# A two-layer attention and mixture-of-experts kernel: four banks for turned rows, another order in four stages

## The chip, the cores and the metric

One core of a Trainium2 chip runs the whole kernel in one launch. The engines are TensorE (PE, matrix products and transposes), VectorE (DVE), ScalarE (ACT), GpSimd (POOL) and SyncE (SP, which here issues DMAs). The metric is the device time of one execution in microseconds, as a median of runs. TensorE has two clock levels, 1.2 and 2.4 GHz; the profile tells which was granted.

## The reference

The input x has 8 x 256 tokens of 512 numbers. Two layers, each an attention and a feed-forward part, are added to it:

```python
x = x + wkv(time_decay, time_first, layernorm(x), ctx)       # a scan over 256 steps
x = x + latent_moe(layernorm(x))    # shared part + 16 latent experts, 8 chosen by each token
x = x + heads(layernorm(x), ctx)    # the third part, below
x = x + routed_moe(layernorm(x))    # 2 shared experts + 16 routed ones, 2 chosen by each token

def latent_moe(x):                  # xl: 128 numbers a token, w: 16 gates a token
    for e in range(16):
        acc += w[:, e:e+1] * ((xl @ rw1[e].T * relu(xl @ rwg[e].T)**2) @ rw2[e].T)
    return shared + acc @ Wup.T

def heads(x, ctx):                  # 4 heads of 128; K and V are the same product
    Q, K = x_head @ Wh, ctx_head @ Wh;  V = K
    A = max(abs(sum_over_batch(Q K^T / sqrt(128) * decay_mask)), 1)
    O = A @ V;  Y = (O - mean) / sqrt(var + 1e-3) * gamma + beta
    return (relu(x @ wg) * Y) @ wo
```

Weights and inputs are float32.

## The kernel before

Every product of float32 numbers is made of two float32r parts, a high part (the number rounded, written by ACT, DVE or POOL) and a low part (the number less its high part). `product` (line 58) issues three matmuls: high x high, high x low, low x high. So each value that PE reads has a copy and a subtraction on other engines before it, and these stand between two products of PE.

Tokens are in 16 tiles of 128, or 4 groups (g) of 512. The kernel is a row of stages, each a block of five instruction streams, one for each engine, in the order in which the code writes them; streams meet by semaphores. Between two blocks all engines wait for each other. There is no planner: the order of a stage is the order of the calls in its functions `_(pool)`, `_(act)`, `_(dve)`, `_(pe)` and `_(sp)`.

- Mix stage (`mix_stage`): the scan, the shared part and the gates of the latent experts. The change doesn't touch it.
- Expert stage (`latent_moe_stage`): 16 experts x 8 halves (a half, m, is one token group and one half of the hidden numbers). For a half n, PE makes a gate product and an up product (`up`); ACT takes relu and square (L865, L870), DVE multiplies with the up bank (`prod`, L907), POOL multiplies by the gates of the tokens (`hid`, L840), ACT rounds that (`hi`, L858, two halves later), DVE subtracts (`lo`, L898), and PE adds into the accumulators (`down`, four halves later). In half 5 of each expert DVE also makes the low part of the next expert's weights (L894), and POOL waits for it ahead of its own work; in the last expert these are the query stage's weights (L1016).
- Query stage (`query_stage`): for each group PE makes the sums with the expert output (`sums`, two row banks), DVE adds them and norms the rows, PE transposes them (`turns`, two turn banks, a high part by ACT and a low part by DVE for each), and makes eight outputs of the group before: queries of four heads (3 matmuls each) and four gate parts (12 matmuls each). Six outputs stand ahead of the turns, two behind.
- Attention stage (`attention_stage`): for each head h ACT and DVE split the context, PE makes keys (`make_keys`), ACT copies them and DVE splits them, PE transposes the keys as values into two banks, makes scores (48 matmuls over 8 batches, two parts t), the keys of the next head, and four outputs. DVE's `attention` makes high and low parts of the mask product.
- Output stage (`output_stage`): a norm over the head outputs, group by group (`norms`), transposed by PE, scaled by ACT, multiplied by the gate parts on DVE (`gate`), split, and multiplied with the output weights. Those weights are loaded at its start, split by ACT and POOL. `Norm` holds the norm's tiles: statistics on DVE, a power on POOL, rows on DVE.
- Route stage (`route_stage`): the router's normed rows are transposed (`x_turns`), split (`high_x` on ACT, `low_x` on DVE), multiplied with the router weights (`logits_part`), transposed back (`turn_logits`), and DVE chooses two experts (`best`, `members`) and plans 47 slots of 128 token places; meanwhile PE does the shared experts (`up_part`, `down_part`). Then a loop over the slots, in which PE is busy without a pause, and the rest of the shared experts.

## Time and profile before

| | |
|---|---|
| median of 3 runs | 1052.8 us (1052.72 to 1053.55) |
| profiled execution | 1054.51 us, of which the span is 1052.8 us |
| busy PE / DVE / ACT / POOL | 87% / 67% / 47% / 34% of the span |
| expert stage | some 216 to 490 us |
| query, attention, output stage | up to some 583, 666 and 736 us |
| route stage up to the slots' loop, then the loop | up to some 806, then 992 us |

The span runs from the first to the last instruction. The share of PE that is missing stands at the borders of stages, and in the mix stage. A row of the timeline gives start, duration, engine, line, operation, tile written and tiles read, and in brackets how long the engine stood idle before it and what ended that.

### The profile page before, as it was taken

The numbers are of one execution on the slowest core, as the hardware profiler recorded it, in microseconds if no ns is written. First come the engines' busy times: TensorE is split into PE (matmuls) and PEld (weight loads), VectorE is DVE, ScalarE is ACT, GpSimd is POOL, SyncE is SP. The second block draws the span as 40 slices with busy tenths as digits, with TensorE's granted clock in tenths as the row PEclk, the third lists the DMA queues.
The fourth block names the chain that finished last, engine by engine and source line by source line (L and its number), as shares of the span: only waits on it lengthen the run. The fifth ranks groups of instructions, "written<-read, shape, count | busy, mean of one in ns | idle before, by whom it ended". The sixth has DMA issues, their size and how long they took to land. (4 is left out here: it accounts for less than half of the span.)

```text
span 1052.8 us, 15007 instructions
## 1 busy us (share of the span) xinstructions
PE 915.0 (87%) x4445; PEld 722.2 (69%) x4447; DVE 707.4 (67%) x1225; ACT 493.8 (47%) x890; POOL 357.5 (34%) x323
## 2 busy tenths in 40 slices
PE   1258768889999999996899798598899999999998
PEld 1246647668787787884777677487767777777676
DVE  5968898756777767777552677588866455455466
ACT  5446633468888888885333465345422011011111
POOL 1130100057778787775000000314201222222174
PEclk9959889999999999998899899799899999999999
DMA  7210100042222121211000210302223677764387
GB/s 230 81 40 4 67 1 0 3 143 111 83 82 110 55 110 58 107 56 50 21 1 1 81 40 0 122 1 80 81 81 129 205 228 242 248 214 135 97 258 219
DMA packets 36728, 101.91 MB, mean 97 GB/s; under 512 B 5120, under 2 KB 5632, under 8 KB 34112
## 3 DMA queue, kind: packets, MB, share of 16 engines
q1 hardware_dynamic: 22880, 67.69, 18.5%
q0 software_dynamic: 6320, 20.71, 6.8%
q10 hardware_dynamic: 7488, 13.01, 3.3%
q8 instruction: 20, 0.33, 0.1%
q14 instruction: 20, 0.16, 0.1%
HBM read 80.56 MB, written 20.84 MB: 96 GB/s over the span
## 5 line engine op out<-in xcount | busy, mean ns | idle before, releaser
L840 POOL TENSOR_TENSOR expert_hid<-expert_prod,expert_gates 128x512 f32<-128x512 f32 x128 | 205.9, 1614 | 64.9 <-DVE expert_w_lo L894 32.5
L907 DVE TENSOR_TENSOR expert_prod<-up,expert_relu 128x512 f32<-128x512 f32 x128 | 88.4, 691 | 80.4 <-ACT expert_relu L870 72.4
L1821 POOL DMA_INDIRECT route_rows<-xn_scratch,slot_token x47 | 44.7, 951 | 185.8 <-PE turn L2210 135.9
L898 DVE TENSOR_TENSOR expert_hidp_lo<-expert_hid,expert_hidp_hi 128x512 fp32r<-128x512 f32 x128 | 101.6, 794 | 0.1
L1873 ACT ACTIVATE route_rows<-up 128x256 f32<-128x256 f32 x47 | 18.0, 384 | 169.2 <-PE up L2223 169.2
L865 ACT ACTIVATE expert_relu<-gate 128x512 f32<-128x512 f32 x128 | 76.2, 595 | 32.0 <-PE gate L61 30.6
L858 ACT ACTIVATE expert_hidp_hi<-expert_hid 128x512 fp32r<-128x512 f32 x128 | 80.5, 629 | 21.2 <-POOL expert_hid L840 18.2
L2233 PE MATMUL row<-w_ring,route_rows 128*128 x188 | 88.3, 593 | 0.0
L870 ACT ACTIVATE expert_relu<-expert_relu 128x512 f32<-128x512 f32 x128 | 79.5, 621 | 0.1
L2059 DVE COPY route_rows<-row 128x512 f32<-128x512 f32 x47 | 32.5, 692 | 42.1 <-PE row L2233 42.1
L59 PE MATMUL out<-xnt_hi,w_front_hi 128*128 128x512 f32 x96 | 42.4, 442 | 16.0 <-issue 14.5
L59 PE MATMUL gate<-latent_p_hi,expert_w_hi 128*128 128x512 f32 x128 | 51.9, 406 | 1.9 <-DVE expert_prod L907 1.0
L952 PE MATMUL acc<-expert_hidp_hi,expert_w_hi 128*128 128x512 f32 x128 | 50.5, 394 | 3.0 <-DVE expert_hidp_lo L898 3.0
L952 PE MATMUL acc<-expert_hidp_hi,expert_w_lo 128*128 128x512 f32 x128 | 50.4, 393 | 0.0
L952 PE MATMUL acc<-expert_hidp_lo,expert_w_hi 128*128 128x512 f32 x128 | 50.2, 392 | 0.0
L61 PE MATMUL gate<-latent_p_hi,expert_w_lo 128*128 128x512 f32 x128 | 50.0, 390 | 0.0
L59 PE MATMUL up<-latent_p_hi,expert_w_hi 128*128 128x512 f32 x128 | 49.9, 390 | 0.0
L61 PE MATMUL up<-latent_p_hi,expert_w_lo 128*128 128x512 f32 x128 | 49.9, 390 | 0.0
L60 PE MATMUL gate<-latent_p_lo,expert_w_hi 128*128 128x512 f32 x128 | 49.9, 390 | 0.0
L60 PE MATMUL up<-latent_p_lo,expert_w_hi 128*128 128x512 f32 x128 | 49.9, 390 | 0.0
L2233 PEld LDWEIGHTS row<-w_ring,route_rows 128*128 128x128 f32 x188 | 32.2, 191 | 22.9 <-issue 22.9
L2223 PE MATMUL up<-route_rows,hid 128*128 128x128 f32 x384 | 46.8, 275 | 0.0
(384 smaller groups left out, 2385.4 us busy)
## 6 DMA issues: line engine op xcount, KB each, us to landing
expert_gates<-gate_scratch SPq DMA_DIRECT2D x16, 1024.0 KB, 5.5
y_scratch<-route_rows ACTq DMA_DIRECT2D x47, 256.0 KB
w_ring<-in_wrt_up SPq DMA_DIRECT2D x16, 512.0 KB, 3.9
w_ring<-in_wrt_down SPq DMA_DIRECT2D x16, 512.0 KB, 5.6
expert_raw<-in_experts SPq DMA_DIRECT2D x16, 384.0 KB, 3.2
x_rows<-in_x SPq DMA_DIRECT2D x4, 1024.0 KB, 5.3
ctx_t<-in_ctx_t SPq DMA_DIRECT2D x4, 1024.0 KB, 5.0
ctx_raw<-in_ctx_t SPq DMA_DIRECT2D x4, 1024.0 KB, 4.8
```

The costliest lines, as they stand in the source:

```text
L59: pe.matmul(out, w[0], x[0], start=first, stop=False)
L60: pe.matmul(out, w[0], x[1], start=False, stop=False)
L61: return pe.matmul(out, w[1], x[0], start=False, stop=last)
L840: pool.tensor_tensor(hid[:, m % 4], prod[:, m % 2], gates[:, i, g * GW:(g + 1) * GW], ALU.mult).then_inc(hid_ready, 1)
L858: act.activation(hidp[0][:, m % 4], hid[:, m % 4], ACT.Copy).then_inc(hid_hi, 1)
L865: act.activation(relu[:, m % 2], gate_bank[m % 2][:, :], ACT.Relu).then_inc(relu_done, 1)
L870: act.activation(relu2[:, m % 2], relu[:, m % 2], ACT.Square).then_inc(relu2_ready, 1)
L898: dve.tensor_tensor(hidp[1][:, m % 4], hid[:, m % 4], whole(hidp[0][:, m % 4]), ALU.subtract).then_inc(hid_lo, 1)
L907: dve.tensor_tensor(prod[:, m % 2], up_bank[m % 2][:, :], relu2[:, m % 2], ALU.mult).then_inc(prod_ready, 1)
L952: done = pe.matmul(acc[g][:, :], w[a][:, :], h[b], start=False, stop=False, skip_group_check=True)
L2223: done = pe.matmul(up_bank[i][:, j * P:(j + 1) * P], w_slot[i][:, col:col + P], xt[i][:, k], start=(k == 0), stop=(k == KD - 1))
L2233: done = pe.matmul(row_bank[i][:, :], mid_t[i][:, j], w_ring[:, bass.ds(place, 1), CU + j * D:CU + (j + 1) * D] .rearrange("p o m -> p (o ...
```

## The change

The change does six things. (1) In the expert stage POOL and DVE swap two operations: DVE multiplies by the gates right behind its product, POOL makes the low part; POOL's waits for the weights' low parts go. (2) In the query stage the two row banks serve as third and fourth bank of the turns, and seven outputs instead of six stand ahead of the turns. The split of head 0's context and of its weights moves from the attention stage to this stage's end. (3) In the attention stage the two key banks serve as third and fourth bank of the values; in head 0 alone scores stand ahead of values, and ACT and DVE follow. The last head makes its outputs batch half by batch half. (4) The first group's statistics and factors of the output norm move to the end of the attention stage, and the output weights are loaded there; their low parts go from POOL to DVE. (5) In the route stage ACT instead of DVE norms the fourth group's rows; the low parts of groups 2 and 3 stand one place sooner. (6) Also there, the fourth logits stand ahead of the third's turn, two up chunks instead of one ahead of the ids' sum, and two row adds inside the placing.

On DVE, from the end of the attention stage (attp_lo is the last head's) into the output stage (yn are normed rows, z gated ones), before:

```order
L1403 SCALAR_TENSOR_TENSOR attp_lo<-att,attp_hi 128x128
L1250 UNCONDITIONAL_BRANCH
L1572 UNCONDITIONAL_BRANCH
L1046 BN_STATS out_norm_stats<-queries 128x6 x4
L1051 BN_AGGR out_norm_meanvar<-out_norm_stats 128x2 x4
L1057 TENSOR_SCALAR yn<-queries,out_norm_meanvar,out_norm_rstd 128x512 x4
L1046 BN_STATS out_norm_stats<-queries 128x6 x4
L1051 BN_AGGR out_norm_meanvar<-out_norm_stats 128x2 x4
L1585 TENSOR_TENSOR z<-yt,ogate 128x512
```

And now, at the same place:

```order
L1427 SCALAR_TENSOR_TENSOR attp_lo<-att,attp_hi 128x128
L1038 BN_STATS out_norm_stats<-queries 128x6 x4
L1043 BN_AGGR out_norm_meanvar<-out_norm_stats 128x2 x4
L1266 UNCONDITIONAL_BRANCH
L1613 UNCONDITIONAL_BRANCH
L1052 TENSOR_SCALAR yn<-queries,out_norm_meanvar,out_norm_rstd 128x512 x4
L1038 BN_STATS out_norm_stats<-queries 128x6 x4
L1043 BN_AGGR out_norm_meanvar<-out_norm_stats 128x2 x4
L1008 TENSOR_TENSOR w_out_lo<-ctx_raw,w_out_hi 128x512 x4
L1627 TENSOR_TENSOR z<-yt,ogate 128x512
```

The first statistics moved ahead of the border of the stages (the two branches), and four weight subtractions came in ahead of the first gate.

On DVE in the route stage, from the second group's low parts (xn3t_early, xn3t_late: turned rows of groups 0 and 1, 2 and 3; top_5 to member: the choice of a group), before:

```order
L1924 TENSOR_TENSOR xn3t_early_lo<-row,xn3t_early_hi 128x4x128 x2
L1103 TENSOR_SCALAR route_rows<-x_rows,route_meanvar,route_rstd 128x512 x4
L1952 COPY logits<-up 128x64
L1955 MAX top_5<-logits 128x8 x4
L1958 MAX_INDEX index<-top_5,logits 128x8 x4
L1976 CAST choice<-index 128x2x4
L1977 TENSOR_TENSOR picked<-expert_no,choice 128x2x64
L1979 TENSOR_TENSOR member<-picked 128x64
L1924 TENSOR_TENSOR xn3t_late_lo<-turn,xn3t_late_hi 128x4x128 x2
L1924 TENSOR_TENSOR xn3t_late_lo<-row,xn3t_late_hi 128x4x128 x2
```

And now:

```order
L1966 TENSOR_TENSOR xn3t_early_lo<-row,xn3t_early_hi 128x4x128 x2
L1966 TENSOR_TENSOR xn3t_late_lo<-turn,xn3t_late_hi 128x4x128 x2
L1966 TENSOR_TENSOR xn3t_late_lo<-row,xn3t_late_hi 128x4x128 x2
L1994 COPY logits<-up 128x64
L1997 MAX top_5<-logits 128x8 x4
L2000 MAX_INDEX index<-top_5,logits 128x8 x4
L2018 CAST choice<-index 128x2x4
L2019 TENSOR_TENSOR picked<-expert_no,choice 128x2x64
L2021 TENSOR_TENSOR member<-picked 128x64
```

The normed rows left DVE, and the third group's low parts stand ahead of the first group's choice.

The diff, cut to its core (unchanged helpers, renamings and imports left out):

```diff
...
@@ latent_moe_stage @@
+            def low(n, m):
+                pool.wait_ge(hid_hi, n + 1)
+                pool.tensor_tensor(hidp[1][:, m % 4], hid[:, m % 4], whole(hidp[0][:, m % 4]),
+                                   ALU.subtract).then_inc(hid_lo, 1)
...
-                    if m % HALVES == DOWN_LAG + 1 and last and m > HALVES:
-                        pool.wait_ge(query_w.lo_ready, 2)
-                    elif m % HALVES == DOWN_LAG + 1:
-                        pool.wait_ge(w_lo, e + i + 2)
-                    pool.wait_ge(prod_ready, n + 1)
-                    wait_count(pool, hid_lo, n - 3)
-                    pool.tensor_tensor(hid[:, m % 4], prod[:, m % 2], gates[:, i, g * GW:(g + 1) * GW],
-                                       ALU.mult).then_inc(hid_ready, 1)
+                    if m >= SPLIT_LAG or not starts(e):
+                        low(e * HALVES + m - SPLIT_LAG, m - SPLIT_LAG)
...
-                    wait_count(dve, hid_ready, n - 1)
                     dve.tensor_tensor(prod[:, m % 2], up_bank[m % 2][:, :], relu2[:, m % 2],
                                       ALU.mult).then_inc(prod_ready, 1)
-                    if m >= SPLIT_LAG or not starts(e):
-                        lo(n - SPLIT_LAG, m - SPLIT_LAG)
+                    if m % HALVES == 0:
+                        dve.wait_ge(gates_loaded[i], e * 8 + 16)
+                    dve.wait_ge(prod_ready, n + 1)
+                    wait_count(dve, hid_lo, n - 3)
+                    dve.tensor_tensor(hid[:, m % 4], prod[:, m % 2], gates[:, i, g * GW:(g + 1) * GW],
+                                      ALU.mult).then_inc(hid_ready, 1)
...
@@ query_stage @@
+        norm_bank = turn_bank + row_bank
...
+            for n in range(2):
+                pool.tensor_copy(kept.w_first[n][:, :], whole(kept.w_head[n][:, 0:P])).then_inc(first_placed, 1)
...
-                outputs(g - 1, range(0, 6))
+                outputs(g - 1, range(FILLS - 1))
                 turned_rows(g)
-                outputs(g - 1, range(6, FILLS))
+                outputs(g - 1, range(FILLS - 1, FILLS))
...
+            for g in range(NG):
+                part = slice(g * GW, (g + 1) * GW)
+                act.activation(latp[0][:, part], kept.ctx_raw[:, part], ACT.Copy).then_inc(ctx_hi, 1)
+                outputs(NG - 1, range(2 * g, 2 * g + 2))
...
+                    if i < 2:
+                        wait_count(pe, lo_ready, (g - 1) * GT + 3 + i)
...
-                    wait_count(pe, lo_ready, g * GT + i - 1)
+                    if i < 2:
+                        wait_count(pe, lo_ready, (g - 1) * GT + i + 1)
+                    else:
+                        pe.wait_ge(row_added, g * GT + GT)
...
@@ attention_stage @@
+        turn_bank = value_bank + key_bank
...
+            sp.wait_ge(ctx_lo, (KD - 1) * NG)
+            for k in range(KD):
+                sp.dma_start(ctx_raw[:, k * D:(k + 1) * D], io["wo"][k * P:(k + 1) * P, :]).then_inc(kept.out_w_loaded, 16)
...
+            norm.pool_start(pool)
+            norm.factors_on_pool(pool, 0)
...
             def head(h, more):
-                values(h)
-                if more:
+                if starts(h):
+                    ctx_parts(h + 1)
+                    attention(h)
+                values(h)
+                if more and not starts(h):
                     ctx_parts(h + 1)
...
+            dve.wait_ge(o_read, (KD - 1) * 4 + 2)
+            for i in range(GT):
+                norm.stats_on_vector(dve, 0, i, kept.queries[:, :, i * P:(i + 1) * P])
+            norm.means_on_vector(dve, 0)
...
+                    if g < 2:
+                        wait_count(pe, value_lo, (h - 1) * NG + 3 + g)
...
+                if starts(h):
+                    turn_values(h)
                 if more:
                     make_keys(h + 1)
                 pe.wait_ge(value_lo, h * NG + NG)
-                pe.wait_ge(att_lo, h * 2 + 2)
                 for n in range(4):
-                    s, half = n // 2, n % 2
+                    s, half = (n % 2, n // 2) if is_last_head(h) else (n // 2, n % 2)
                     wait_count(pe, o_read, h * 4 + n - 1)
                     for t in range(2):
+                        if n == 0:
+                            pe.wait_ge(att_lo, h * 2 + t + 1)
...
@@ output_stage @@
-            norm.on_pool(pool, 0)
-            split.on_pool(pool, range(len(split.parts)))
-            norm.on_pool(pool, 1)
+            norm.factors_on_pool(pool, 1)
...
+            def first_gate_and_weights():
+                split.on_vector(dve, range(len(split.parts)))
+                gate(0, 0)
...
@@ route_stage @@
             high_x(2)
+            normed_x(3)
             logits_copy(1)
...
             low_x(1)
-            normed_x(3)
+            low_x(2)
             dve.wait_ge(set_pool, 2)
             members(0, best(0))
-            low_x(2)
+            low_x(3)
             members(1, best(1))
-            low_x(3)
...
+                add_rows(0, (0,))
...
+                add_rows(0, (1,))
...
             logits_part(2)
+            logits_part(3)
             turn_logits(2)
-            logits_part(3)
             turn_logits(3)
...
-            up_part(1, (0,))
+            up_part(1, (0, 1))
             sum_ids()
-            up_part(1, (1, 2, 3))
+            up_part(1, (2, 3))
```

## Rows read from the trace of the kernel before

**Rows 1.** The page's slices of the span: granted TensorE clock, tenths, 40 slices

```profile
PEclk9959889999999999998899899799899999999999
```

**Rows 2.** Tile view of expert_hid (ns min/median/max; idle us, times), POOL's groups

```profile
L840 POOL TENSOR_TENSOR expert_hid<-expert_prod,expert_gates x128: 1276/1672/1752, 220.4 to 485.1; 128x512 f32<-128x512 f32 x128
L898 DVE TENSOR_TENSOR expert_hidp_lo<-expert_hid,expert_hidp_hi x128: 680/682/1772, 223.5 to 487.4; 128x512 fp32r<-128x512 f32 x128
  DVE expert_w_lo L894: 32.5, 15
...
L1010 POOL TENSOR_TENSOR w_out_lo<-route_rows,w_out_hi 128x512 fp32r<-128x512 f32 x4 | 5.1, 1280 | 1.4 <-ACT w_out_hi L1004 1.4
```

**Rows 3.** Timeline, PE, border of two experts: start us, us, instruction, idle before

```profile
450.60 0.39 PE L952 MATMUL acc<-expert_hidp_lo,expert_w_hi 128*128 128x512 f32 x1
450.83 0.39 PE L952 MATMUL acc<-expert_hidp_hi,expert_w_lo 128*128 128x512 f32 x1
451.29 0.50 PE L59 MATMUL gate<-latent_p_hi,expert_w_hi 128*128 128x512 f32 x1
451.63 0.39 PE L60 MATMUL gate<-latent_p_lo,expert_w_hi 128*128 128x512 f32 x1
```

**Rows 4.** Timeline, POOL, DVE and PE at the end of the expert stage

```profile
481.79 2.97 POOL L840 TENSOR_TENSOR expert_hid<-expert_prod,expert_gates 128x512 f32<-128x512 f32 x2 [2.69 <-DVE w_head_lo L1016]
484.89 3.21 DVE L898 TENSOR_TENSOR expert_hidp_lo<-expert_hid,expert_hidp_hi 128x512 fp32r<-128x512 f32 x3
489.19 0.63 PE L952 MATMUL acc<-expert_hidp_hi,expert_w_lo 128*128 128x512 f32 x1
```

**Rows 5.** Timeline, PE, third turn of a group in the query stage

```profile
520.63 1.23 PE L1210 MATMUL turn<-ident,xn 128*128 128x128 f32 x8 [1.32 <-DVE xn2t_lo L1189]
```

**Rows 6.** Timeline, DVE and PE in head 0 of the attention stage

```profile
591.21 2.49 DVE L1372 TENSOR_TENSOR keyp_lo<-keys,keyp_hi 128x512 fp32r<-128x512 f32 x4
594.51 1.94 PE L1443 MATMUL value<-ident,keys 128*128 128x128 f32 x8 [3.44 <-DVE valuep_lo L1385]
603.61 0.44 PE L59 MATMUL key<-latent_p_hi,head_w_hi 128*128 128x512 f32 x1
606.78 0.39 PE L59 MATMUL o<-valuep_hi,attp_hi 128*128 128x512 f32 x1
```

**Rows 7.** Timeline, PE, a later head's values and the last head's outputs

```profile
615.26 1.29 PE L1443 MATMUL value<-ident,keys 128*128 128x128 f32 x8 [1.18 <-DVE valuep_lo L1385]
660.13 0.47 PE L59 MATMUL o<-valuep_hi,attp_hi 128*128 128x512 f32 x1 [1.34 <-issue]
```

**Rows 8.** Timeline, DVE and PE at the start of the output stage

```profile
671.10 2.87 DVE L1057 TENSOR_SCALAR yn<-queries,out_norm_meanvar,out_norm_rstd 128x512 f32<-128x512 f32 x4 [1.55 <-POOL out_norm_rstd L1043]
671.70 0.93 PE L1644 MATMUL turn<-ident,yn 128*128 128x128 f32 x2 [5.84 <-DVE yn L1057]
680.04 4.33 PE L1644 MATMUL turn<-ident,yn 128*128 128x128 f32 x16 [2.99 <-DVE yn L1057]
```

**Rows 9.** Timeline, ACT, DVE and PE around the route stage's start

```profile
730.90 2.93 ACT L1099 ACTIVATE route_rows<-x_rows,route_offset,route_rstd 128x512 f32<-128x512 f32 x4 [1.87 <-POOL route_offset L1096]
745.45 4.56 DVE L1103 TENSOR_SCALAR route_rows<-x_rows,route_meanvar,route_rstd 128x512 f32<-128x512 f32 x4
749.92 0.21 DVE L1952 COPY logits<-up 128x64 f32<-128x64 f32 x1
751.86 1.28 DVE L1924 TENSOR_TENSOR xn3t_late_lo<-turn,xn3t_late_hi 128x512 fp32r<-128x512 f32 x2
752.69 1.23 PE L2148 MATMUL turn<-ident,route_rows 128*128 128x128 f32 x8 [3.10 <-DVE xn3t_late_lo L1924]
765.22 0.50 PE L59 MATMUL up<-xn3t_early_hi,w_shup_hi 128*128 128x512 f32 x1 [0.32 <-DVE logits L1952]
784.09 0.50 PE L59 MATMUL row<-w_shdown_hi,hid5p_hi 128*128 128x512 f32 x1 [1.51 <-DVE x_rows L1936]
793.69 1.56 PE L2202 MATMUL plan<-route_rows,shared_w_raw 128*128 128x94 bf16 x32 [1.01 <-DVE route_rows L2024]
```

More of the change, by code:

```diff
@@ L40 @@
 SLOTS = 2 * NT + E1 - 1
-LN_EPS = 1e-5
+LN_EPS, GN_EPS = 1e-5, 1e-3
 NEVER = -1e38
@@ L106, in starts, with is_last_head @@
     return isinstance(n, int) and n == 0
-def is_last(g):
-    return isinstance(g, int) and g == NG - 1
+def is_last_head(h):
+    return isinstance(h, int) and h == KD - 1
 def mix_stage(nc, kept, io):
@@ L921, in _ @@
             pair_of_experts(E0 - 2, last=True)
-            for m in range(2 * HALVES - SPLIT_LAG, 2 * HALVES):
-                lo((E0 - 2) * HALVES + m, m)
             for g in range(NG):
@@ L1194, in _ @@
                 rows(g)
+            for g in range(NG):
+                part = slice(g * GW, (g + 1) * GW)
+                dve.wait_ge(ctx_hi, g + 1)
+                dve.tensor_tensor(latp[1][:, part], kept.ctx_raw[:, part], whole(latp[0][:, part]),
+                                  ALU.subtract).then_inc(ctx_lo, 1)
         @block.tensor
@@ L1231, in both @@
                 sums(g)
-                outputs(g - 1, range(0, 6))
+                outputs(g - 1, range(FILLS - 1))
                 turns(g)
-                outputs(g - 1, range(6, FILLS))
+                outputs(g - 1, range(FILLS - 1, FILLS))
             sums(0)
@@ L1273, in attention_stage @@
         ones_set, o_filled, o_read = sem("att_ones_set"), sem("o_filled"), sem("o_read")
+        norm = kept.out_norm
         block = ctx.enter_context(nc.Block())
@@ L1302, in ctx_parts @@
             def ctx_parts(h):
[L1303 to L1306 removed]
+                act.wait_ge(ctx_loaded, h * 16)
                 wait_count(act, key_filled, h * NG)
@@ L1341, in head @@
             def head(h, more):
-                values(h)
+                if not starts(h):
+                    values(h)
                 if more:
                     ctx_parts(h + 1)
+                if starts(h):
+                    values(h)
+                if more:
                     read_keys(h + 1)
@@ L1406, in head @@
             def head(h, more):
+                if starts(h):
+                    ctx_parts(h + 1)
+                    attention(h)
                 values(h)
-                if more:
+                if more and not starts(h):
                     ctx_parts(h + 1)
-                wait_count(dve, o_filled, h * 4)
-                attention(h)
+                if not starts(h):
+                    wait_count(dve, o_filled, h * 4)
+                    attention(h)
                 if more:
@@ L1453, in head @@
                     done.then_inc(scored, 1)
+                if starts(h):
+                    turn_values(h)
                 if more:
@@ L1491, in output_stage @@
         split = Split(mem, "out_w", [(io["wo"][k * P:(k + 1) * P, :], w_out[0][:, k], w_out[1][:, k], D) for k in range(KD)],
-                      raw=kept.router_norm.rows[1])
-        norm = Norm(mem, "out_norm", GN_EPS, kept.passed)
+                      raw=[kept.ctx_raw[:, k * D:(k + 1) * D] for k in range(KD)], loaded=(kept.out_w_loaded, kept.out_w_loaded))
+        norm = kept.out_norm
         shared, router = kept.shared_split, kept.router_norm
@@ L1529, in _ @@
         def _(sp):
-            split.load(sp)
             load_shared(sp, kept, io)
@@ L1539, in _ @@
             act.dma_start(gamma_beta[:, :, :], io["gamma_beta"]).then_inc(small_loaded, 16)
-            split.on_scalar(act, range(len(split.parts)))
+            act.wait_ge(kept.out_w_loaded, 16 * KD)
+            for n, (_, hi, _, _) in enumerate(split.parts):
+                act.activation(hi, split.raw_part(n), ACT.Copy).then_inc(split.hi_ready, 1)
             act.wait_ge(small_loaded, 16)
@@ L1574, in norms @@
             def norms(g, meanwhile=None):
-                for i in range(GT):
-                    norm.stats_on_vector(dve, g, i, out_row(g, i))
-                norm.meanvar_on_vector(dve, g, meanwhile)
+                if g > 0:
+                    for i in range(GT):
+                        norm.stats_on_vector(dve, g, i, out_row(g, i))
+                    norm.meanvar_on_vector(dve, g, meanwhile)
                 wait_count(dve, turned, g * KD)
@@ L1913, in _ @@
         def _(dve):
-            def normed_x(g):
-                dve.wait_ge(router.rstd_ready, g + 1)
-                for i in range(GT):
-                    dve.wait_ge(turned, (g - 2) * GT + i + 1)
-                    dve.wait_ge(row_stored[g % 2][i], 16)
-                    router.row_on_vector(dve, kept.x, g * GT + i, xn[g % 2][:, i, :])
             def low_x(g):
```

83 lines of the change are left out of this document (40 added, 43 removed).

## Prediction

> **What bounds the kernel now.** I read the page's slices first, then the waits of TensorE (PE) in order of time, then the timelines of the engines around each of its gaps. PE is the engine that sets the end: its clock row shows full speed nearly everywhere, and the places below 9 [rows 1] are the ends and starts of stages. So a stage is shorter only where PE stands still or runs at the lower clock, and I go through the stages and count PE's gaps. All times below that are not rows are estimates in the old run's clock.
>
> **Experts (216 to 490 us).** GpSimd (POOL) now multiplies by the gates, VectorE (DVE) subtracts; the two change places. PE starts a matmul every 0.23 us, and a half of an expert is nine of them, 2.04 us. Per half POOL needs 1.67 (median) and DVE one PSUM multiply and one subtraction of 0.68 [rows 2]. After: DVE multiplies twice (2 x 0.69, one short wait between), POOL subtracts. POOL's subtraction of this size costs 1.28 where DVE leaves it alone [rows 2]; the multiply's own 1.28 minimum and 1.67 median bound it from both sides while DVE runs, so I take 1.67. Both engines stay under 2.04, and PE sets the pace as before.
> Two things change. First, at each expert's sixth half POOL waits for DVE's low weights: 32.5 us in 15 waits [rows 2]. The product it holds then comes late to ScalarE (ACT), which holds its squares, DVE's next product, and so PE: one start 0.46 after the last and a restart of 0.34, where 0.23 is normal [rows 3], so 0.34 a time, 5.1 us for 15. Without the wait DVE makes that product itself at once; but DVE's low weights (768 wide) now stand ahead of its next product. Bounds: all 5.1 back, or nothing. Nothing in the trace decides, so I take the middle, 2.6.
> Second, the tail. POOL starts the product of half 125 (of 0 to 127) only at 481.79, after 2.69 of waiting for the query weights' low parts, and DVE's last three subtractions run from 484.89 to 488.1, so the last accumulation ends at 489.82 [rows 4]. After: products 125 to 127 leave DVE at about 480.7, 483.2, 484.5; ACT rounds 126 and 127 until 483.8 and 485.2; POOL subtracts 126 from 484.0, 127 from 485.4 (1.28, DVE is done by then) until 486.7; PE ends by 487.8. Gain 2.0. At the start DVE rather than POOL waits for the first gates, which holds product 1 by 0.6; PE was held 0.8 for product 2 there anyway: a loss of at most 0.2, left out of the sum. Sum 4.6.
>
> **Query stage.** Turns of a row group have two banks; each of three groups makes PE wait 1.3 us for the low part of the first turn [rows 5]. With four banks turns 2 and 3 go into the row banks, empty by then since the norm needs all four sums. The next sums now need those banks back: PE has one output of 12 matmuls (2.8 us) between, ACT and DVE need until about 1.7 us after the last turn, so nothing waits, except for group 1, where no output stands between: 0.2 lost. One output is moved ahead of the turns, which adds cover. Gain 3 x 1.3 - 0.2 = 3.7. The parts of head 0's context, and its head weights, go into this stage's end, under 20 us of PE work.
>
> **Attention.** Head 0: PE starts keys about 1.1 sooner. But the scores wait for DVE's low keys, which end at 593.7 (591.21 + 2.49) [rows 6]: without the context parts ahead of them, and with ACT reading keys right after the queries, I get 591.8. The scores then start after a gap of 3.9, where a gap of 3.44 stood before the second values. After that gap eight transposes took 1.94, against 1.29 in a later head [rows 7], and scores stood until 603.61 [rows 6]: they ran at the lower clock. The old stretch from 594.51 took 9.1; without its eight transposes, but slow for longer, I give the new scores 8.5: they end at about 600.3, then 16 transposes until 602.4. Now the new order costs: keys of head 1 need banks that still hold values, and DVE works off the attention of head 0 first, so value parts 2 and 3 are low only at 603.7 and 604.4: PE waits 1.3 and makes keys one by one behind ACT's copies. The outputs start at 606.8, as before (606.78, rows 6). I take 0; -2 if the clock holds, +2 if values too run slow.
> Heads 1 to 3: the wait of 1.2 to 1.3 before the third turn [rows 7] goes, in all 3.7. What is next late there, DVE's attention, ends 1.5 before PE's outputs need it.
>
> **Output stage.** Last head: PE waits for both attention parts (1.34); the first part is ready before the scores end, so three matmuls (0.7) fit into the wait [rows 7]. The order of the four outputs puts the first batches ahead. The second output (12 matmuls of 0.23 from 660.13) and ACT's copy of it end near 663.7, now 663.0; DVE's statistics then take 2.8 to 665.9, POOL's factors 1.55 [rows 8] to 667.4, and this, not ACT's last copy (665.8), now ends the stage. Normed rows start 0.2 later at about 667.6, against 671.10; the first turn at 668.2 against 671.70 [rows 8]: 3.5. The second turn is the one that matters: DVE takes 1.9 for the four normed rows (2.87 beside POOL's weight split [rows 8], which goes; I take 1.9), the second statistics until about 672.2, four weight subtractions of 0.6, the first gate 0.7, and norms again from 675.2; PE's second turn starts at 675.9 instead of 680.04 [rows 8]. PE still stands some 3 us before it, at the low clock. The rest follows in step. Gain 4.1, with the 0.7; the bounds are 2.5 (the statistics or POOL's chain slower by 1.6) and 6 (clock regained sooner).
> The weights' load moves under head 3; POOL's four subtractions become DVE's, on the path, and are counted.
>
> **Router.** PE idles 3.10 before the fourth group's turns [rows 9], for the third group's low part on DVE, which stands behind four normed rows (4.56) and the first group's choice. After: DVE splits the third group at once, ACT norms the rows (2.93 for four in the old run [rows 9]), and the turns start at 749.6 where PE fell idle. Then 16 transposes (2.1), 4 small turns (0.4), two logits of 12 matmuls (5.7), a turn (0.4): 758.1; ACT's copy and the last turn, 759.3. DVE still has two choices of 1.94 (749.92 to 751.86, [rows 9]) from 758.2; the copy that frees the bank is the first step of the second, done at 760.4, where PE's up part stood at 765.22. Gain 4.8.
> Then the shared experts' rows: PE waits 1.51 for row adds behind DVE's placing, and 1.01 for the ids [rows 9]. The two adds now stand inside the placing, early enough: 1.6 back, DVE's sum unchanged. The second up chunk (2.8) fills the time until the ids, which come when they did: of what remained there, 1.3 more. Gain 2.9, which stands only if the first slot's rows are there: their fetch starts about 5 us before PE wants them.
>
> **Sum.** 4.6 + 3.7 + 0 + 3.7 + 4.1 + 4.8 + 2.9 = 23.8. The profiled execution took 1054.5 (a span of 1052.8 and 1.7 around it): 1030.7 after. It lies 1.7 over the median of the runs, 1052.8, so the forecast for a median is 1029.
>
> **A page on the shared port.** In the rows the same POOL multiply takes 1.28 or 1.67, and DVE's subtraction 0.68 in the median and up to 1.77 [rows 2]. The Trainium skill, SBUF — State Buffer, Who interferes with whom, says that a DVE instruction with two SBUF inputs and a GpSimd one that reads SBUF exclude one another, and the second to issue blocks fully. By that rule DVE's new gate product, which stands between two products that PE waits for, can be held behind POOL.
>
> **Rivals.**
> Slower: in the experts DVE's gate product is held behind POOL's subtraction in each half. DVE's half is 1.4 of 2.04, so up to 0.64 costs nothing; a full block of 1.28 makes it 2.7, 128 x 0.62 = 79 us more, some 1110. It beats the other gains (21) from a mean block of 0.64 + 21/128 = 0.80. For it: the 1.77 in rows 2. Against: DVE's median of 0.68 under the same traffic, and the order in time: POOL starts 1.2 after a gate is filled and ends before DVE's product at 2.7. Chance 0.08.
> Late elsewhere: the next wait takes it back where two orders meet. Head 0 loses 2, the expert borders keep their 2.6 because DVE's low weights take POOL's place, the router's 2.9 is lost because DVE's plan and the fetch decide, output gives 2.5: 1029 + 2 + 2.6 + 2.9 + 1.6 = 1038. For it: all four hang on DVE. Chance 0.22.
> More: the clock does not fall before head 0's scores or the output's turns (slow scores cost 2, slow turns about 2.4 each), and the borders vanish: 1029 - 2 - 2.5 - 2.5 = 1022. Against: the gaps of 3 to 4 us remain. Chance 0.10.
> Banks or orders that change nothing: the three waits of [rows 5] and [rows 7] end on exactly the banks that are added. Chance 0.01.
>
> **Numbers.** The forecast's chance is 0.59; its own range, from the terms' bounds, 1023 to 1036. With half of the late and the good case the range is 1019 to 1043. A measurement of this kernel tells about 0.2% (2 us) from no change: faster 0.90, same 0.02, slower 0.08.
>
> **What would show it.** The expert stage: subtractions on POOL of 1.3 to 1.7 us, DVE's gate product near 0.69, PE's start-to-start at the borders 0.23. If that product reads over 1.4, the slower case is on. Query: no wait at the third turn. Head 0: a new PE wait before keys of some 1.3 on value parts. Output: first turn 3.5 after the old order's place, a second gap near 3. Router: no wait before the fourth turns, up part 4.8 sooner. The forecast is wrong if DVE's gate product is blocked, or if a wait of more than 2 us stands at a place not named here.

## The result and the profile after

The changed kernel takes 1024.1 us (median of 4 runs, 1023.4 to 1027.1) against 1052.8 before: 28.7 us less, a ratio of 0.9731 (95% interval 0.9718 to 0.9745). In five later runs: 1022.5 against 1053.1, 0.9714 (0.9693 to 0.9734). The forecast was 1029 with a range of 1019 to 1043. The time lies in the range, 5 us under the forecast, and those 5 us are several terms that were too small and two that were too large.

To put the two profiles beside each other I take ten points in time that exist in every kernel (PE's starts, and the end of the last head's outputs), and the time between neighbours. "Unaltered" is the spread of the same stretch in those kernels below, made from the kernel before, that don't touch it.

| stretch, by PE's first instruction in it | before | after | change | forecast | unaltered |
|---|---|---|---|---|---|
| start to the experts' first gate product | 216.70 | 216.47 | -0.23 | 0 | 215.95 to 216.51 |
| experts, to the first sums of the query stage | 274.80 | 269.06 | -5.74 | -4.6 | 274.90 to 274.96 |
| query stage, to the first keys | 93.75 | 86.58 | -7.17 | -4.8 (3.7 and 1.1) | 92.20 to 92.34 |
| head 0, to its first output | 21.53 | 21.39 | -0.14 | +1.1 | 20.10 to 21.87 |
| to the last head's last output's end | 59.08 | 53.36 | -5.72 | -4.4 | 59.04 to 60.69 |
| output stage, to the route stage's first turn | 70.34 | 66.76 | -3.58 | -3.4 | 70.05 to 70.94 |
| router, to the first up product | 29.02 | 23.03 | -5.99 | -4.8 | 28.55 to 29.26 |
| to the first slot's turn | 41.20 | 40.09 | -1.11 | -2.9 | 41.16 to 41.20 |
| slots and the rest | 241.62 | 240.23 | -1.39 | 0 | 240.03 to 241.57 |

The changes add up to 31.1; the spans differ by 30.9 (1052.8 and 1021.9), the times of the runs by 28.7 and 30.5. The last line's 1.4 is hardly more than what that stretch varies by itself. The query stage's 7.2 is not such a difference, though its line looks like it: its first 12 sums take 4.64 in both profiles, at a mean clock of 0.66 and 0.65, and 3.38 at full clock in the three unaltered kernels. So 93.75 belongs beside 86.58, and 92.2 to 92.3 beside the 85.18 of the changed kernel's second profile, whose first sums take 3.38 too: -7.2 and -7.1.

The page's slices of the changed kernel, the granted clock in tenths, beside [rows 1]:

```profile
PEclk9999889999999999999799999799999999999999
```

Behind the experts two low places remain: the query stage's first turns and the output stage's start.

The experts by tile, as [rows 2] (ns min/median/max; then idle us and times):

```profile
L903 DVE TENSOR_TENSOR expert_hid<-expert_prod,expert_gates x128: 691/693/1078, 219.6 to 479.1; 128x512 f32<-128x512 f32 x128
L829 POOL TENSOR_TENSOR expert_hidp_lo<-expert_hid,expert_hidp_hi x128: 1284/1300/2102, 221.8 to 480.9; 128x512 fp32r<-128x512 f32 x128
...
  ACT expert_hidp_hi L853: 79.4, 112
```

DVE's gate product is 0.69 in the median and never over 1.08, so the slower rival didn't come; POOL now stands idle 79.4 us for ACT's roundings instead of 32.5 for DVE's weights. PE at a border between experts, as [rows 3], timeline:

```profile
457.51 0.39 PE L944 MATMUL acc<-expert_hidp_hi,expert_w_lo 128*128 128x512 f32 x1
457.74 0.39 PE L59 MATMUL gate<-latent_p_hi,expert_w_hi 128*128 128x512 f32 x1
```

0.23 from start to start, where 0.46 and then 0.34 stood. The tail of the experts on DVE, POOL and PE, as [rows 4]:

```profile
474.38 1.78 DVE L1008 TENSOR_TENSOR w_up_lo<-ctx_raw,w_up_hi 128x512 fp32r<-128x512 f32 x1
476.09 0.68 DVE L1008 TENSOR_TENSOR w_head_lo<-ctx_raw,w_head_hi 128x512 fp32r<-128x512 f32 x1
476.69 0.68 DVE L897 TENSOR_TENSOR expert_prod<-up,expert_relu 128x512 f32<-128x512 f32 x1
477.40 1.04 DVE L903 TENSOR_TENSOR expert_hid<-expert_prod,expert_gates 128x512 f32<-128x512 f32 x1
...
474.10 1.52 POOL L829 TENSOR_TENSOR expert_hidp_lo<-expert_hid,expert_hidp_hi 128x512 fp32r<-128x512 f32 x1 [0.23 <-ACT expert_hidp_hi L853]
476.13 1.76 POOL L829 TENSOR_TENSOR expert_hidp_lo<-expert_hid,expert_hidp_hi 128x512 fp32r<-128x512 f32 x1 [0.52 <-ACT expert_hidp_hi L853]
...
477.95 0.50 PE L944 MATMUL acc<-expert_hidp_hi,expert_w_hi 128*128 128x512 f32 x1 [1.01 <-POOL expert_hidp_lo L829]
480.95 0.50 PE L944 MATMUL acc<-expert_hidp_hi,expert_w_hi 128*128 128x512 f32 x1 [2.02 <-POOL expert_hidp_lo L829]
482.19 0.80 PE L944 MATMUL acc<-expert_hidp_hi,expert_w_hi 128*128 128x512 f32 x1 [0.28 <-POOL expert_hidp_lo L829]
```

The query weights' first subtraction, issued 0.28 behind one of POOL's, takes 1.78; the second, issued 0.04 ahead of POOL's next, takes 0.68. PE's three gaps add up to 3.31; before they were 2.96 in all:

```profile
483.67 0.50 PE L952 MATMUL acc<-expert_hidp_hi,expert_w_hi 128*128 128x512 f32 x1 [1.25 <-DVE expert_hidp_lo L898]
485.63 0.50 PE L952 MATMUL acc<-expert_hidp_hi,expert_w_hi 128*128 128x512 f32 x1 [0.99 <-DVE expert_hidp_lo L898]
487.31 0.50 PE L952 MATMUL acc<-expert_hidp_hi,expert_w_hi 128*128 128x512 f32 x1 [0.72 <-DVE expert_hidp_lo L898]
```

Third turns of the query stage ([rows 5]), head 0 ([rows 6]) and the output's start ([rows 8]), PE:

```profile
514.08 1.03 PE L1226 MATMUL turn<-ident,xn 128*128 128x128 f32 x8
514.95 1.04 PE L1226 MATMUL row<-ident,xn 128*128 128x128 f32 x8
...
579.67 0.39 PE L59 MATMUL score<-queryp_hi,keyp_hi 128*128 128x256 f32 x1 [3.55 <-DVE keyp_lo L1396]
590.33 0.47 PE L59 MATMUL key<-latent_p_hi,head_w_hi 128*128 128x512 f32 x1 [1.61 <-DVE valuep_lo L1409]
593.50 0.39 PE L59 MATMUL o<-valuep_hi,attp_hi 128*128 128x512 f32 x1
...
641.79 0.49 PE L59 MATMUL o<-valuep_hi,attp_hi 128*128 128x512 f32 x1 [0.55 <-DVE attp_lo L1427]
650.03 4.41 PE L1692 MATMUL turn<-ident,yn 128*128 128x128 f32 x16 [3.17 <-DVE yn L1052]
```

The third turn follows the second without a wait. Head 0's two long waits are for the low keys and, newly, for the low values. The output's first turns start 3.17 after the last output instead of 5.84, but all 16 take 4.41. In the route stage ([rows 9]) the fourth group's turns, the row adds and the ids have no wait left. The up part's start, and two stretches of it by windows (from:to, us, busy us and count of PE, PEld, DVE, ACT and POOL, granted clock, DMA):

```profile
735.12 0.41 PE L2207 MATMUL up<-ident,hid 16*128 16x16 f32 x4 [0.74 <-ACT hid L1906]
736.65 0.50 PE L59 MATMUL up<-xn3t_early_hi,w_shup_hi 128*128 128x512 f32 x1 [1.11 <-DVE logits L1994]
...
737.00:739.00 2.00, 2.00 (x8) 1.63 (x7) 1.30 (x12) 0.00 (x0) 0.00 (x0) 0.75 0.02 4
739.00:741.00 2.00, 2.00 (x6) 1.18 (x6) 0.00 (x0) 0.00 (x0) 0.00 (x0) 0.50 0.00 0
```

Behind two short waits the clock falls to 1.2 GHz in the middle of the up part's first chunk; its 12 matmuls take 4.38 (3.03 before).

### The profile page after: what moved, and what is told of

Its sections match the earlier page's. It is cut to its first block and busy times, and to the rows that moved or that the text cites. A ratio compares the mean times of both kernels' runs of the same rounds, so it can differ in the third digit from the quotient of the medians.

```text
span 1021.9 us, 15005 instructions
## 1 busy us (share of the span) xinstructions
PE 906.4 (89%) x4446; PEld 720.0 (70%) x4447; DVE 711.9 (70%) x1225; ACT 489.7 (48%) x894; POOL 334.5 (33%) x319
## 5 line engine op out<-in xcount | busy, mean ns | idle before, releaser
L829 POOL TENSOR_TENSOR expert_hidp_lo<-expert_hid,expert_hidp_hi 128x512 fp32r<-128x512 f32 x128 | 187.0, 1466 | 79.4 <-ACT expert_hidp_hi L853 79.4
L903 DVE TENSOR_TENSOR expert_hid<-expert_prod,expert_gates 128x512 f32<-128x512 f32 x128 | 100.8, 787 | 7.0 <-POOL expert_hidp_lo L829 1.1
L2103 DVE COPY route_rows<-row 128x512 f32<-128x512 f32 x47 | 32.5, 692 | 37.9 <-PE row L2275 37.9
```

The lines of the kernel that those rows point to most:

```text
L829: pool.tensor_tensor(hidp[1][:, m % 4], hid[:, m % 4], whole(hidp[0][:, m % 4]), ALU.subtract).then_inc(hid_lo, 1)
L903: dve.tensor_tensor(hid[:, m % 4], prod[:, m % 2], gates[:, i, g * GW:(g + 1) * GW], ALU.mult).then_inc(hid_ready, 1)
```

## The experiments

**The exchange in the experts alone, on the kernel before** (the first block of the diff, nothing else).

> The kernel before with the exchange of POOL and DVE in the experts alone. Theory A (from the two traces): all 15 border stalls of 0.34 go (5.1), the stage starts some 0.4 sooner, and the tail gives nothing, since DVE's split of the first query weights is held behind POOL's subtraction: -5.5 (-5.1 to -6.0). Theory B (the forecast's terms): 2.6 from the borders and 2.0 from the tail, -4.6, with a gap at the tail of under 1.3 in all.

Measured: 1047.6, ratio 0.9939 (0.9926 to 0.9952). Its expert stretch is 269.09, the same as in the whole change to 0.03, so -5.7 is this part's gain. Of that 5.1 is the 15 borders; the rest stands at the stage's start (PE waits 0.2 for the first products where it waited 1.0). The tail gives nothing: the query weights' subtraction is 1.78 here too. Theory A.

**POOL's waits for the low weights taken away, without the exchange.**

```diff
-                    if m % HALVES == DOWN_LAG + 1 and last and m > HALVES:
-                        pool.wait_ge(query_w.lo_ready, 2)
-                    elif m % HALVES == DOWN_LAG + 1:
-                        pool.wait_ge(w_lo, e + i + 2)
```

> The kernel before, POOL still multiplying by the gates, without POOL's waits for DVE's low weights (they order nothing that POOL reads). Theory A: the border stall is that wait alone, so it goes without the exchange as well: -4.5 to -6. Rival B: the wait is there because POOL's multiply and DVE's wide subtraction hold one another up; without it one is blocked by the other at each border and PE's stall stays: 0 to -1.5, with 15 stalls of 0.3 or more in PE's row.

Measured: 1057.2, ratio 1.0033 (1.0020 to 1.0046), slower. The expert stretch is 279.98, 5.2 longer. By tile and by waits, then POOL, DVE and PE at one border:

```profile
L890 DVE TENSOR_TENSOR expert_w_lo<-expert_raw,expert_w_hi x15: 2049/2053/2053, 229.5 to 467.8; 128x768 fp32r<-128x768 f32 x15
PE gate L59 <- DVE expert_prod L903: 6.7, 16, 0.7
...
450.32 1.67 POOL L836 TENSOR_TENSOR expert_hid<-expert_prod,expert_gates 128x512 f32<-128x512 f32 x1 [0.58 <-DVE expert_prod L903]
450.76 2.05 DVE L890 TENSOR_TENSOR expert_w_lo<-expert_raw,expert_w_hi 128x768 fp32r<-128x768 f32 x1
452.68 0.39 PE L948 MATMUL acc<-expert_hidp_hi,expert_w_lo 128*128 128x512 f32 x1
453.47 0.50 PE L59 MATMUL gate<-latent_p_hi,expert_w_hi 128*128 128x512 f32 x1 [0.40 <-DVE expert_prod L903]
```

All 15 wide subtractions take 2.05 instead of 0.95: each is issued 0.43 to 0.44 after a POOL multiply and ends some 0.8 after that has ended, and PE's border costs 0.68 rather than 0.34. Rival B, and worse than it said. So the old waits were a cheap way round a collision. In the changed kernel the two meet as well, but the other way round:

```profile
457.76 0.95 DVE L889 TENSOR_TENSOR expert_w_lo<-expert_raw,expert_w_hi 128x768 fp32r<-128x768 f32 x1
457.77 3.80 POOL L829 TENSOR_TENSOR expert_hidp_lo<-expert_hid,expert_hidp_hi 128x512 fp32r<-128x512 f32 x2 [0.52 <-ACT expert_hidp_hi L853]
459.83 1.74 POOL L829 TENSOR_TENSOR expert_hidp_lo<-expert_hid,expert_hidp_hi 128x512 fp32r<-128x512 f32 x1
```

DVE issues 0.01 to 0.02 ahead and keeps its 0.95 (all 15 times, 950/951/955 ns); POOL's subtraction, from 457.77 to about 459.83, is the one that waits, and POOL's low part has slack. The Trainium skill, SBUF — State Buffer, Who interferes with whom, says that a DVE instruction with two SBUF inputs and a GpSimd one that reads SBUF lock each other out and that the issue order decides which of them stands still; the rows above agree with it in both orders. The two kernels differ in POOL's operation too; the tail's pair above shows both orders with the same two operations in one kernel (1.78 and 0.68).

**Four banks for the query stage's turns alone, on the kernel before.**

> The kernel before with the query stage's turns in four banks and seven outputs ahead of the turns, nothing else. Theory A: each of the three waits costs 1.3 and the restart behind it 0.35, 4.96 in all, less 0.1 for the first sums' new wait: -4.8. Theory B (the forecast): only the waits count, 3 x 1.3 - 0.2: -3.7.

Measured: 1049.2, ratio 0.9952 (0.9935 to 0.9969). Its query stretch is 87.75. Its first sums run at the low clock (4.65), as in the kernel before (4.64), so it is set against that kernel's 93.75: -6.0. From the first of a group's turns to the next output it is 1.66 (519.73 to 521.39) instead of 3.34 (518.27 to 521.61): 1.68 for a wait of 1.32. The restart of 0.35 behind a wait counts: 5.0 for three groups. The rest is clock, at the second group's sums (windows as above, the kernel before, then this one):

```profile
505.27:509.88 4.61, 4.53 (x15) 3.18 (x14) 3.62 (x6) 0.72 (x2) 0.00 (x0) 0.67 0.00 0
505.07:508.54 3.47, 3.40 (x13) 2.10 (x13) 2.92 (x5) 0.00 (x0) 0.00 (x0) 1.00 0.00 0
```

These 12 sums take 4.35 to 4.61 in the four kernels with two banks and 3.33 to 3.49 in all those with four. With two banks PE waits 0.65 in the middle of group 0's turns, with four some 0.65 behind them; why the clock is up sooner then stays open. Theory A for the price of a wait; the clock's 1.1 is in neither theory.

**The router's part alone, on the kernel before.**

> The kernel before with the router's part alone (normed rows on ACT, two logits in a row, adds inside the placing, two up chunks ahead of the ids). Theory A (from the two traces): 6.0 up to the up part and 1.1 behind it, -7.1; the up part's first chunk is slow (4.4 rather than 3.0) after two waits. Theory B (the forecast): 4.8 and 2.9, -7.7, with no slow chunk. If the up part's chunk stays at full clock here, the slow one is due to what the other parts moved.

Measured: 1045.2, ratio 0.9910 (0.9894 to 0.9926). Up to the up part 22.97 (before 29.02): -6.05. From there to the first slot's turn 38.51 (before 41.20): -2.7, where the whole change has -1.1. The same two waits as in the whole change stand ahead of the up part, and the clock holds:

```profile
757.76 0.42 PE L2159 MATMUL up<-ident,hid 16*128 16x16 f32 x4 [0.74 <-ACT hid L1858]
759.29 0.50 PE L59 MATMUL up<-xn3t_early_hi,w_shup_hi 128*128 128x512 f32 x1 [1.11 <-DVE logits L1946]
...
761.00:763.00 2.00, 2.00 (x11) 1.48 (x10) 0.04 (x1) 0.60 (x1) 0.00 (x0) 1.00 0.00 0
```

So the order gives the 2.7 that were forecast (2.9), and the fallen clock takes 1.6 of it in the whole change. Theory A has the first stretch right, Theory B the second, with no slow chunk: what slows it in the whole change is something that the other parts moved.

**The query weights' low parts behind the last gate product, on the changed kernel.**

```diff
-                    elif m % HALVES == DOWN_LAG + 1:
+                    if last and m == 2 * HALVES - 1:
                         query_w.on_vector(dve, range(2))
```

> The changed kernel, with DVE's split of the first two query weights moved behind the last gate product of the experts. Theory A: that split, held 1.78 behind POOL's subtraction, is what kept the tail's 2.0 from coming; moved away, product 126 starts at about 475 rather than 476.7 and PE ends the stage 1.5 to 2 earlier: -1.5 to -2 against the changed kernel (1022.3). Rival B: the tail is bound by POOL, whose last two subtractions (1.3 to 1.7 each) follow one another whatever DVE does: within 0.5 of the changed kernel, and the query weights, now late, may hold the next stage.

Measured: 1022.3, ratio 0.9715 (0.9696 to 0.9735), a time that can't be told from the changed kernel's; the trace can. POOL's last three subtractions, then PE's accumulations and the next stage's first sum:

```profile
475.70 4.71 POOL L829 TENSOR_TENSOR expert_hidp_lo<-expert_hid,expert_hidp_hi 128x512 fp32r<-128x512 f32 x3 [0.51 <-ACT expert_hidp_hi L853]
...
478.79 0.51 PE L944 MATMUL acc<-expert_hidp_hi,expert_w_hi 128*128 128x512 f32 x1 [0.77 <-POOL expert_hidp_lo L829]
480.47 0.50 PE L944 MATMUL acc<-expert_hidp_hi,expert_w_hi 128*128 128x512 f32 x1 [0.71 <-POOL expert_hidp_lo L829]
483.69 0.77 PE L59 MATMUL row<-w_up_hi,latent_p_hi 128*128 128x512 f32 x1 [2.25 <-PEq L777]
```

PE's gaps are 2.0 in all (0.54, 0.77, 0.71), and the last accumulation ends 2.0 sooner after the experts' start. Of this 0.6 is lost again: the two weight subtractions, still beside POOL, take 1.77 and 1.76 and hold the last latent part, on which the next stage waits. The stretch is 267.65, so -1.4. Theory A in its cause, a little under its number.

**Head 0's values ahead of its scores again, on the changed kernel** (four banks and the earlier context parts stay).

```diff
-                if not starts(h):
-                    turn_values(h)
+                turn_values(h)
                 pe.wait_ge(key_lo, h * NG + NG)
...
-                if starts(h):
-                    turn_values(h)
                 if more:
                     make_keys(h + 1)
```

ACT's and DVE's order for head 0 becomes that of the other heads as well.

> The changed kernel, with head 0's values again turned ahead of its scores (four value banks and the context parts in the query stage stay). Theory A (the forecast's view: the order gives nothing; the 1.3 found at head 0 came from keys that start sooner): the changed kernel's time, within 1. Theory B: the order brings the 1.3 and more, since the scores no longer wait for the values' low parts: slower by 1.3 to 3 than the changed kernel.

Measured: 1018.9, ratio 0.9670 (0.9654 to 0.9686), faster than the change (0.9731 and 0.9714). Head 0's stretch is 17.80 instead of 21.39, and every other stretch is as in the changed kernel. Both theories were wrong: A saw no difference, B one of the other sign. PE and DVE:

```profile
580.41 1.41 DVE L1406 TENSOR_TENSOR valuep_lo<-value,valuep_hi 128x256 fp32r<-128x256 f32 x4
...
580.55 0.39 PE L59 MATMUL score<-queryp_hi,keyp_hi 128*128 128x256 f32 x1 [1.81 <-DVE keyp_lo L1393]
587.64 0.45 PE L59 MATMUL key<-latent_p_hi,head_w_hi 128*128 128x512 f32 x1
590.80 0.39 PE L59 MATMUL o<-valuep_hi,attp_hi 128*128 128x512 f32 x1
```

The values' 16 transposes fill 1.74 of the wait for the low keys (1.81 left of 3.55), and DVE splits the values from 580.41, during the scores, not behind the attention's steps from 588.11; so the wait of 1.61 ahead of the next keys goes, with its restart. 1.74 and 1.61, with some 0.2 of restart, are the 3.6.

**PE kept busy ahead of the output's turns, on the changed kernel.** A helper issues transposes of the identity into a bank that isn't in use.

```diff
+def keep_busy(pe, kept, bank, n):
+    for _ in range(n):
+        pe.transpose(bank[:, 0:P], kept.ident[:, :], kept.ident[:, :])
...
+            keep_busy(pe, kept, row_bank[3], 22)
             turns(0)
+            keep_busy(pe, kept, row_bank[3], 22)
             for g in range(NG):
```

> The changed kernel, with 22 extra transposes of the identity on PE ahead of each of the output stage's first two groups of turns (into a bank that is unused there), so that PE isn't idle in the two gaps of 3.2. Theory A: PE's idle time ahead is what drops the clock to 1.2 GHz there; the turns then take 2.1 rather than 4.4 each, and the second group's part of that, 2.2, plus up to 0.7 of the first reach the end: -2 to -3 (1021.5). Rival B: the clock stays low for another reason, or the time given back is spent waiting for DVE's normed rows, whose end sets the second turns: 0 to +1 against the changed kernel.

Measured: 1023.4, ratio 0.9727 (0.9708 to 0.9745). The output stretch is 66.76, the changed kernel's to 0.01. PE, then the clock of the second turns:

```profile
651.92 1.91 PE L1698 MATMUL turn<-ident,yn 128*128 128x128 f32 x16
657.65 2.61 PE L1698 MATMUL turn<-ident,yn 128*128 128x128 f32 x8 [1.42 <-DVE yn L1058]
...
658.00:660.00 2.00, 1.73 (x7) 1.35 (x8) 2.00 (x4) 0.87 (x2) 0.00 (x0) 0.70 0.15 58
660.00:662.00 2.00, 2.00 (x11) 1.85 (x10) 1.79 (x4) 1.44 (x3) 0.00 (x0) 0.50 0.00 0
```

The first turns run at full speed (1.91 for 16 instead of 4.41) right behind the extra work, so idleness ahead of them is what had dropped the clock. It brings nothing: the second turns start when DVE's normed rows are there (657.65; 657.59 without the extra work), and behind an idle 1.42 the clock falls in them again. Rival B.

**The same ahead of the query stage's first turns, head 0's scores and the up part.**

> The changed kernel, with the same kind of extra transposes ahead of the query stage's first turns (34) and first second sums (4), of head 0's scores (24), and in the router's two gaps ahead of the up part (5 and 7). Theory A: the clock holds; the router's up chunk takes 3.0 rather than 4.4 (-1.4), head 0's scores 5.6 rather than 7.3 (up to -1.5), the query stage's first turns and sums -1 to -2: -3.5 in all (1020.5), of which 1 to 3.5 may be given back to waits for DVE. Rival B: the low stretches hide behind DVE and ACT, or the extra work delays the real: 0 to +1.5.

Measured: 1018.7, ratio 0.9682 (0.9667 to 0.9698). Head 0: scores 5.77 instead of 7.28, stretch 19.86, -1.5. Up part: PE at its start and the clock,

```profile
731.11 0.98 PE L107 MATMUL row<-ident 128*128 128x128 f32 x7
732.29 0.50 PE L59 MATMUL up<-xn3t_early_hi,w_shup_hi 128*128 128x512 f32 x1 [0.19 <-DVE logits L2004]
...
732.00:735.00 3.00, 2.81 (x13) 2.17 (x12) 1.91 (x17) 0.01 (x1) 0.00 (x0) 1.00 0.01 3
```

a chunk of 3.01, and 38.45 to the first slot's turn instead of 40.09, -1.6: the router's lost 1.6 was the clock. The query stage has 85.48. Its first sums, ahead of the extra work, are slow (4.65), and the four profiles of kernels with this stage as changed whose first sums are slow (4.64 to 5.46) have 86.57 to 86.64: -1.1, at the first turns (1.12 for eight instead of 1.97). Theory A.

**The changed kernel again, and what the runs point to.** On one chip: the changed kernel; a kernel with head 0's values first, the query weights split on DVE just ahead of the last latent part, and the extra transposes at query, head 0 (12) and up part; and this with the output's start altered too.

```diff
+                if g == NG - 1:
+                    query_w.on_vector(dve, range(2))
                 dve.wait_ge(acc_hi, g + 1)
...
+            split.on_pool(pool, range(2, KD))
             norm.factors_on_pool(pool, 1)
...
-                split.on_vector(dve, range(len(split.parts)))
+                split.on_vector(dve, range(2))
```

(The first hunk is in both, the other two in the last.)

> The changed kernel unaltered, as a measure beside the next two on one chip. Every theory: its first ratio, 0.973 (0.9718 to 0.9745), some 1024.

> The changed kernel with head 0's values turned ahead of its scores again, the first query weights split on DVE only ahead of the last latent part, and the extra transposes ahead of the query stage's first turns (34, 4), of head 0's scores (12 now, the gap being 1.8) and of the up part (5, 7). Theory A, the gains stand at different places and add: tail 2.4, values first 3.6, query 1.1, head 0's clock 1.5, up chunk 1.4: -10 against the changed kernel (1014). Rival B: they meet the same waits for DVE: -5 to -6, as the best two alone.

> The kernel before this one, with two of the four output weights split on POOL rather than DVE, and 16 and 24 extra transposes ahead of the output stage's first two groups of turns. Theory A: DVE's normed rows of group 1, not PE's clock, set the second turns; with 1.2 less ahead of them and the clock held the output stage is 1 to 2 shorter (1012.5). Rival B: POOL's subtraction (1.3 to 1.8) beside DVE's holds DVE up by as much as it takes off it: 0 to +1.

Measured: 1022.5, ratio 0.9714 (0.9693 to 0.9734); 1013.3, 0.9621 (0.9602 to 0.9641); 1012.6, 0.9613 (0.9594 to 0.9633). The second is 9.3 faster than the change, Theory A: experts 266.74 (-2.3; the third kernel, the same there, has 267.74), query stage 84.84 (-1.7), head 0 16.33 (-5.1), up part 38.46 (-1.6). The third can't be told from it by time; its output stretch is 66.24 (66.81), -0.6. DVE's second normed rows start 0.7 sooner there, counted from the last head's end (9.34 and 10.05), and the second turns are slow once more, after an idle 1.16. Theory A in that DVE's rows set the second turns; the clock didn't hold, and the gain is under its size.

## Why the prediction was right in sum, and where not

**Experts, 4.6; it was 5.7.** The pace held as worked out: both engines under 2.04, PE at 0.23. The borders gave all 5.1 of the two bounds (nothing or all), and I had taken the middle. The term was mis-sized because I left open whether DVE's low weights would stand in the next product's way; in the runs it goes with which of DVE and POOL issues first at that moment (0.95 or 2.05, all 15 times each). The start, put at a loss of up to 0.2, gained 0.6. The tail failed: the step "products 125 to 127 leave DVE at about 480.7, 483.2, 484.5" gave DVE's two query-weight subtractions their free price and no neighbour, though the 1.77 in [rows 2] shows what a neighbour can cost. The Trainium skill, SBUF — State Buffer, Who interferes with whom, which the prediction cited for the gate product, speaks of pairs of this kind. The first took 1.78, product 126 came late, and the 2.0 weren't there. PE's wait of 2.02 there is one of over 2 us at a place that the prediction hadn't named, by its own words a sign of being wrong. The run with the split behind the last product shows that the last accumulation can end 2.0 sooner, of which 1.4 reach the stretch. That the whole term came within 1.1 is in part luck: the errors of the borders and the tail cancel.

**Query, 3.7; it was 6.0.** The three waits went, as placed. Each wait's price lacked the restart of 0.36, which the same prediction had counted at the experts' borders: 1.1 in all. The loss of 0.2 at group 1's sums is 0.1. Put at nothing was the clock of these sums, which the four banks bring to full speed: 1.1. The 7.2 between the two profiles is these 6.0 and 1.2 of sooner keys (1.1 forecast): PE waits 1.30 ahead of them instead of 2.49.

**Head 0, nothing; it was 0.1 and the keys' 1.2.** Gap before the scores 3.55 (3.9 forecast), scores 7.3 (8.5), the new wait 1.61 (1.3): the steps were right, the first two a little too dear, the third a little too cheap. What was missed is the other half of the question. I compared the new order with the old kernel, found a draw, and didn't see that the draw was made of a gain of some 5 from banks and sooner keys and a loss of 3.6 from the order.

**Heads 1 to 3 and the last, 4.4; it was 5.7.** Three waits go and the last head's is 0.55 instead of 1.34. No run has this part alone, but the rows show where it comes from: from the start of a head's values to its scores it is 1.67 instead of 3.27 to 3.35, 1.6 to 1.7 for waits of 1.18 to 1.27. So again the restarts, 0.4 each, are the difference.

**Output, 3.4 (and 0.7 in the last head); it was 3.6.** Both turns came where they were put: the first after 3.17, the second after another 3.15 at the low clock. DVE's chain sets the second, as was said.

**Router, 4.8 and 2.9; 6.0 and 1.1.** Up to the up part the steps held, and 0.8 more came from the start: the first turns to the first logits took 5.10 before, with the clock at 0.63 from 736 to 740, and 4.31 after. Behind it the adds and the ids wait no more, as forecast, worth 2.7 by the run with this part alone. The step that failed is one that the sum put at nothing: the up part's first chunk, right behind the two waits, was left at its old 3.03, and it ran at half clock in its middle (4.38).

So the forecast's 23.8 was short by restarts (2.3), half the borders (2.5), the experts' start (0.6), the clock of the second group's sums (1.1), head 0 with its sooner keys (1.3), the router (1.2) and what the last stretch varies by (1.4); too long by the tail (2.0) and the up chunk's clock (1.6). That the sum came within 5 of the time owes something to errors of both signs. The rivals: "slower" fell with the 0.69 of the gate product. "Late elsewhere" had the right suspects, DVE's subtractions where two orders meet, and the wrong places. "More" came by half: the borders vanished (2.5). Its other half, a clock that doesn't fall, didn't come by itself; kept up by extra work it was worth 3.1 at head 0 and the up part, 1.1 at the query stage's first turns, and nothing at the output's.

## What to carry to other kernels

A wait of PE is worth its length and its restart, and an order that looks like a draw should be split into its parts and each undone once: here one step of the third part cost 3.6. Before a wait between DVE and POOL is taken away, look at whether it keeps two instructions with SBUF inputs apart; it may be cheaper than the collision, and the cure is an order in which the engine that has slack issues second. Filling PE's gap helps only where PE, and not the engine it waits for, sets the next start.

## What the runs showed of the hardware that I had not expected

Idle times of 0.74 and 1.11 us, with 0.4 of work between, were followed by a fall of the clock to 1.2 GHz in five kernels with the whole change in them (the up chunk took 4.4 to 4.6), and not in the kernel with the router's part alone, where the same instructions stood at the same distances (3.05). After a single idle time of 1.16 or 1.42 ahead of the output's second turns it fell as well. In the kernel before it stayed at full speed after 1.32 (the third turns of [rows 5]) and after 1.51 (at 784.09, [rows 9]). So the length of the idle time alone doesn't decide it; what else does stays open.

A subtraction of 128x768 on DVE took 0.95, issued 0.01 to 0.02 ahead of a subtraction of POOL, or 2.05, issued 0.43 to 0.44 behind a multiply of 1.67 of POOL, in 15 of 15 cases each. DVE's product with one input in PSUM kept its 0.68 to 0.69 beside the same POOL work.
